# A graph kernel of four layers: the order of TensorE's work in attention, the first of equal rows, and the place of a comparison's operand

**Profiler page.** How to read it: one execution, slowest core, us unless ns; L and a number is a source line. 1 busy time by engine, 2 the same in 40 slices (tenths; PEclk the granted TensorE clock), 3 DMA queues, 4 the chain that set the end, 5 groups by cost and what they waited for, 6 DMA issues and landing times. The chain is left out here.

```text
span 4875.6 us, 30472 instructions
## 1 busy us (share of the span) xinstructions
PE 2345.5 (48%) x8870; PEld 1413.8 (29%) x8870; DVE 2974.1 (61%) x3609; ACT 933.1 (19%) x1345; POOL 3540.1 (73%) x3150
## 2 busy tenths in 40 slices
PE   7810155666477770000342223047766477775652
PEld 3400033433344440000342223012222244443331
DVE  8865066665677764666632222046666599997774
ACT  0011011111244441111000000024444111111110
POOL 8777676662777726777488888877775677777777
PEclk9955555555699995555555555568888678877776
DMA  1034234332244432222122222245543111111100
GB/s 27 10 120 143 36 87 89 82 84 63 88 145 146 145 138 74 64 78 65 32 5 5 5 5 5 5 115 159 156 151 123 32 29 29 31 27 30 27 25 9
DMA packets 348967, 327.80 MB, mean 67 GB/s; under 512 B 223275, under 2 KB 295862, under 8 KB 347596
## 3 DMA queue, kind: packets, MB, share of 16 engines
q1 hardware_dynamic: 85600, 236.67, 13.6%
q0 software_dynamic: 144256, 45.62, 9.8%
q10 hardware_dynamic: 118944, 43.56, 3.7%
HBM read 170.38 MB, written 156.58 MB: 67 GB/s over the span
## 5 line engine op out<-in xcount | busy, mean ns | idle before, releaser
L1353 POOL DMA_INDIRECT sum_table<-e_add_rows,e_add_idx x392 | 654.5, 1670 | 174.8 <-issue 118.3
L534 POOL DMA_INDIRECT d_ring<-g_table,pos x392 | 390.9, 997 | 217.4 <-issue 124.1
L534 POOL DMA_INDIRECT c_ring<-x_table,pos x392 | 397.7, 1015 | 202.5 <-issue 125.6
L534 POOL DMA_INDIRECT b_ring<-h_table,src x392 | 406.3, 1036 | 177.3 <-issue 114.7
L534 POOL DMA_INDIRECT g_ring<-x_table,pos x392 | 410.9, 1048 | 169.7 <-issue 119.1
L344 POOL DMA_INDIRECT x_dst<-in_x,dst x392 | 432.9, 1104 | 129.0 <-issue 129.0
L1889 PE MATMUL g_pX<-w,g_h_T 128*128 128x512 f32 x784 | 440.2, 712 | 173.8 <-DVEq L1746 173.8
L534 POOL DMA_INDIRECT f_ring<-con_table,pos x392 | 417.6, 1065 | 133.4 <-issue 126.5
L1709 POOL DMA_INDIRECT out_x<-g_out_rows,end_index x392 | 425.8, 1086 | 119.5 <-issue 119.5
L1618 PE MATMUL f_pH<-f_T,w2in 128*128 128x448 f32 x672 | 316.8, 617 | 274.2 <-DVE f_T L1510 274.2
L1400 PE MATMUL e_pS<-e_values,e_equal 128*128 128x17 f32 x784 | 168.6, 374 | 416.3 <-DVEq L1373 416.3
(11 more groups left out here) (342 smaller groups left out, 5248.3 us busy)
## 6 DMA issues: line engine op xcount, KB each, us to landing
f_sums<-sum_table ACTq DMA_DIRECT2D x126, 238.0 KB
sum_table<-c_zero SPq DMA_DIRECT2D x39, 715.0 KB, 5.3
g_table<-c_g SPq DMA_DIRECT2D x42, 448.0 KB, 2.4
h_table<-a_xp SPq DMA_DIRECT2D x28, 560.0 KB, 3.5
a_x<-in_x SPq DMA_DIRECT2D x28, 448.0 KB, 6.0
b_h_node<-h_table ACTq DMA_DIRECT2D x28, 448.0 KB, 4.6
b_x_node<-in_x SPq DMA_DIRECT2D x28, 448.0 KB, 3.5
x_table<-b_x_node SPq DMA_DIRECT2D x28, 448.0 KB, 2.5
```

Source lines behind the costliest of these rows:

```text
L534: pool.indirect_dma_start(out=ring[:, t, :], out_offset=None, in_=table, in_offset=bass.IndirectOffsetOnAxis(ap=idx[:, c * C + t:c * C + t ...
L1353: pool.indirect_dma_start(out=g.sums[b], out_offset=bass.IndirectOffsetOnAxis(ap=aidx[:, c % 2, t:t + 1], axis=0), in_=add[:, c % 2, t, :] ...
```

**Old kernel.**

| what | us |
|---|---|
| median of 3 runs (4885.79 to 4892.55) | 4888.4 |
| the profiled execution's own time | 4877.32 |
| its span | 4875.6 |
| busy in the span: POOL, DVE, PE, ACT | 3540.1, 2974.1, 2345.5, 933.1 |
| table stage, first chunk of attention's gathers begins at | 573.28 |
| VectorE's idle time before its first instruction in attention, at 572.71 | 95.75 |
| one chunk of attention in the middle (VectorE's read of the sum carry, 904.69 to 949.17) | 44.5 |
| first gather of the stage after attention | 1223.81 |
| first and last scatter of the symmetric stage begin at | 2414.1, 3186.3 |

**Task.**

```python
h = jnp.maximum(_layernorm(x, axis=-1), 0.0)
# attention: softmax over the edges of each destination, with a loop at each node
h = h @ W
e = jax.nn.leaky_relu((h @ att_src)[src] + (h @ att_dst)[dst], 0.2)
m = jax.ops.segment_max(e, dst, num_segments=N)
ex = jnp.exp(e - m[dst])
alpha = ex / jax.ops.segment_sum(ex, dst, num_segments=N)[dst]
x = x + jax.ops.segment_sum(alpha[:, None] * h[src], dst, num_segments=N) + bias
...
# third layer: sums in both directions
rows, cols = jnp.concatenate([i, j]), jnp.concatenate([j, i])
neighbor_sum = jax.ops.segment_sum(conical[cols], rows, num_segments=N_NODES)
deg = jax.ops.segment_sum(jnp.ones_like(rows, dtype=x.dtype), rows, num_segments=N_NODES)
```

**Modification.** There are three parts. In attention TensorE turns each carry back directly after its turn; the projections move behind that, and VectorE adds the second node chunk's projection later in the chunk. In the symmetric stage each row carries one more column with a power of two that falls from partition to partition; the product sums it over equal rows, and a row is first where the sum is at most twice its own power; the multiplication and the reduction that counted earlier equal rows go, and the comparison has two buffers. In the table stage the high parts of the histogram are compared with a copy of the numbers that lies in PSUM in f32, where it was SBUF in f16. The diff, cut to its core:

```diff
         w = g.norm
+        highs = w.bank[:, Norm.USED:Norm.USED + HIGH]
...
                 nc.vector.tensor_tensor(hoth[:, c % 2], bc_feat(part[:, 1, c * C:(c + 1) * C], HIGH),
-                                        bc_tile(wide[:, 0:HIGH], C), ALU.is_equal)
...
+            nc.vector.tensor_copy(highs, wide_i[:, 0:HIGH])
...
                 less_max(c)
                 if more:
                     w.spread(dve, n)
-                add_x1("n", 2 * c + 1)
-                if more:
                     w.finish(dve, n, hd[:, 1 - c % 2])
                     dve.drain()
                 values(c)
                 if more:
                     dst_scores(c + 1)
+                add_x1("n", 2 * c + 1)
                 sums(c)
                 if c:
                     add_x1("e", c - 1)
...
             pe.wait_ge(made, 1)
-            for k in range(2):
-                quads("n", k)
-                project("n", k)
-            for c in range(EC):
+            quads("n", 0)
+            project("n", 0)
+            quads("n", 1)
+            for c in range(EC):
+                more = c + 1 < EC
                 if c:
                     quads("e", c - 1)
                 mx.turn(pe, c, most[:, C - 1:C])
-                if c:
-                    project("e", c - 1)
                 mx.turn_back(pe, c)
-                if c + 1 < EC:
-                    quads("n", 2 * c + 2)
+                project("n", 2 * c + 1)
                 pe.wait_ge(cum_ready, c + 1)
                 if c:
                     pe.wait_ge(kept, c)
                 nc.tensor.matmul(prow, cum[:, C - 1:C].to_broadcast([P, K1]), g.ident[:], start=True, stop=True).then_inc(cum_rowed, 1)
+                if c:
+                    project("e", c - 1)
+                if more:
+                    quads("n", 2 * c + 2)
                 pe.wait_ge(kept, c + 1)
                 nm.turn(pe, c, run[:, :, C - 1])
-                if c + 1 < EC:
+                nm.turn_back(pe, c)
+                if more:
                     project("n", 2 * c + 2)
-                nm.turn_back(pe, c)
-                if c + 1 < EC:
                     quads("n", 2 * c + 3)
-                    project("n", 2 * c + 3)
             quads("e", EC - 1)
             project("e", EC - 1)
...
-        eq, eqb = sb("equal", [P, C, P]), sb("equal_before", [P, C, P])
-        val, add = sb("values", [P, 2, C, CW]), sb("add_rows", [P, 2, C, CW])
+        eq = sb("equal", [P, 2, C, P])
+        val, add = sb("values", [P, 2, C, CW + 1]), sb("add_rows", [P, 2, C, CW])
+        power_i, power, twice = sb("power_i", [P, 1], i32), sb("power", [P, 1]), sb("twice_power", [P, 1])
         aidx = sb("add_idx", [P, 2, C], i32)
-        rank, shift = sb("rank", [P, C]), sb("shift", [P, C])
+        first, shift = sb("first", [P, C]), sb("shift", [P, C])
         pB = ctx.enter_context(nc.psum_tensor("e_pB", [P, C * P], f32))
         pS = ctx.enter_context(nc.psum_tensor("e_pS", [P, 512], f32))
-        val_ready, spread, eq_ready, summed, add_ready, idx_ready = (
-            S(x) for x in ("val_ready", "spread", "eq_ready", "summed", "add_ready", "idx_ready"))
+        sums = pS[:, 0:C * (CW + 1)].rearrange("p (t w) -> p t w", w=CW + 1)
...
+            nc.gpsimd.iota(power_i[:], pattern=[[0, 1]], base=(127 + 63) << 23, channel_multiplier=-(1 << 23)).then_inc(powers, 1)
...
+            dve.wait_ge(powers, 1)
+            nc.vector.tensor_copy(power[:], power_i[:].bitcast(f32))
+            dve.drain()
+            nc.vector.tensor_scalar(twice[:], power[:], 2.0, None, ALU.mult)
+            for a in range(2):
+                nc.vector.tensor_copy(val[:, a, :, CW], power[:, 0:1].to_broadcast([P, C]))
...
                 dve.wait_ge(spread, c + 1)
-                if c:
-                    dve.wait_ge(summed, c)
-                nc.vector.tensor_tensor(eq[:], pB[:].rearrange("p (t k) -> p t k", k=P), bc_feat(g.posF[:, part(c)], P), ALU.is_equal)
+                nc.vector.tensor_tensor(eq[:, a], pB[:].rearrange("p (t k) -> p t k", k=P), bc_feat(g.posF[:, part(c)], P), ALU.is_equal)
+                nc.vector.tensor_scalar(shift[:], g.posF[:, part(c)], g.trash[:, 0:1], None, ALU.subtract)
                 dve.drain().then_inc(eq_ready, 1)
-                nc.vector.tensor_tensor(eqb[:], eq[:], bc_tile(g.before[:], C), ALU.mult)
-                nc.vector.tensor_scalar(shift[:], g.posF[:, part(c)], g.trash[:, 0:1], None, ALU.subtract)
-                dve.drain()
-                nc.vector.tensor_reduce(rank[:], eqb[:], AX.X, ALU.add)
-                dve.drain()
-                nc.vector.scalar_tensor_tensor(out=shift[:], in0=rank[:], scalar=0.0, in1=shift[:], op0=ALU.is_equal, op1=ALU.mult)
...
+                dve.wait_ge(summed, c + 1)
+                nc.vector.tensor_scalar(first[:], sums[:, :, CW], twice[:, 0:1], None, ALU.is_le)
+                dve.drain().then_inc(sums_read, 1)
+                nc.vector.tensor_tensor(shift[:], first[:], shift[:], ALU.mult)
...
                     pe.wait_ge(add_ready, c)
+                    pe.wait_ge(sums_read, c)
                 for t in range(C):
-                    last = nc.tensor.matmul(pS[:, t * CW:(t + 1) * CW], eq[:, t, :], val[:, c % 2, t, :], start=True, stop=True)
+                    last = nc.tensor.matmul(sums[:, t, :], eq[:, c % 2, t, :], val[:, c % 2, t, :], start=True, stop=True)
                 last.then_inc(summed, 1)
...
+                act.wait_ge(sums_read, c + 1)
+                nc.scalar.copy(add[:, c % 2], sums[:, :, 0:CW]).then_inc(add_ready, 1)
```

More of the change, by code:

```diff
@@ L354, in hot_high @@
                 nc.vector.tensor_tensor(hoth[:, c % 2], bc_feat(part[:, 1, c * C:(c + 1) * C], HIGH),
-                                        bc_tile(wide[:, 0:HIGH], C), ALU.is_equal)
+                                        bc_tile(highs, C), ALU.is_equal)
             def hot_low(n):
@@ L1322, in stage_symmetric @@
         SW = lambda name: g.lasting(f"e_{name}")
-        eq, eqb = sb("equal", [P, C, P]), sb("equal_before", [P, C, P])
-        val, add = sb("values", [P, 2, C, CW]), sb("add_rows", [P, 2, C, CW])
+        eq = sb("equal", [P, 2, C, P])
+        val, add = sb("values", [P, 2, C, CW + 1]), sb("add_rows", [P, 2, C, CW])
+        power_i, power, twice = sb("power_i", [P, 1], i32), sb("power", [P, 1]), sb("twice_power", [P, 1])
         aidx = sb("add_idx", [P, 2, C], i32)
-        rank, shift = sb("rank", [P, C]), sb("shift", [P, C])
+        first, shift = sb("first", [P, C]), sb("shift", [P, C])
         pB = ctx.enter_context(nc.psum_tensor("e_pB", [P, C * P], f32))
         pS = ctx.enter_context(nc.psum_tensor("e_pS", [P, 512], f32))
-        val_ready, spread, eq_ready, summed, add_ready, idx_ready = (
-            S(x) for x in ("val_ready", "spread", "eq_ready", "summed", "add_ready", "idx_ready"))
+        sums = pS[:, 0:C * (CW + 1)].rearrange("p (t w) -> p t w", w=CW + 1)
+        powers, val_ready, spread, eq_ready, summed, sums_read, add_ready, idx_ready = (
+            S(x) for x in ("powers", "val_ready", "spread", "eq_ready", "summed", "sums_read", "add_ready", "idx_ready"))
         R = len(g.sums)
@@ L1408, in _ @@
                     wait_added(act, c - 2)
-                nc.scalar.copy(add[:, c % 2].rearrange("p t w -> p (t w)"), pS[:, 0:C * CW]).then_inc(add_ready, 1)
+                act.wait_ge(sums_read, c + 1)
+                nc.scalar.copy(add[:, c % 2], sums[:, :, 0:CW]).then_inc(add_ready, 1)
 def sum_back(nc, dve, g, car, fil, c, out):
```

**Outcome.** Run time went down by 3.1%.

The changed kernel takes 4737.1 us (median of 4 runs, 4732.2 to 4747.1) against 4890.5 us before (4885.8 to 4892.9): a ratio of 0.969, 95% interval 0.9672 to 0.9709, 153 us less. The profiled executions took 4877.3 us, less than every timed run of before, and 4732.2 us, so the two spans, 4875.6 and 4730.4 us, differ by only 145.2 us. That difference splits by stage as follows; each stretch runs between starts of indirect transfers on GpSimd, or to VectorE's first instruction where the symmetric stage begins. "Gather" is a transfer that reads rows by index, "scatter" one that adds rows to a table by index.

A forecast was written before the change was run, and what follows sets the result against it. GpSimd, with 392 indirect transfers in each of the three touched stages, was taken to set the pace. 4888 - 85 - 30 - 46 + 2 = 4729 us; predicted 4730 us, 8 times in 10 between 4700 and 4770 us.

The forecast's parts named there:

- Attention: Attention stage: VectorE no longer waits for late carries, GpSimd's 37.2 us a chunk becomes the limit; 85 us gained together.
- release waits: Attention's gathers: GpSimd's waits for VectorE's ring release, counted as gained, 53 us.
- tail: End of attention, after its last gather: shrinks from 73.9 to about 42 us, 32 us gained.
- Table stage: Table stage: with high parts in PSUM, gathers beside the comparison take their neighbours' time, 14 x 2.1 = 30 us gained.
- Symmetric stage: Symmetric stage: without the multiplication that ranks equal rows, held scatters fall from 5.11 to 1.55 us, 13 x 3.56 = 46 us.
- Finding first rows from the sums: Symmetric stage, first chunk: the sum read for "first" adds about 1 us; the forecast's sum has + 2.
- The way to the other side: Attention: new TensorE order puts a further projection before each carry, 200 us, ending near 5012 us; slower by over 0.2%: 0.02.
- Stages that were not touched: Stage after attention, fourth stage and the rest: forecast difference 0 us each.

**Why the prediction was right, and where its terms were off.**

The kernel became 153 us faster where 158 were forecast, and the main cause is the same in all three stages: GpSimd, which issues 392 indirect transfers in each and sets the pace, is held up less. About half, 74 of the 145 us between the two profiled executions, comes from attention, where VectorE no longer waits for carries and so releases GpSimd's buffers in time; 42 come from the symmetric stage and 30 from the table stage, where a long instruction of VectorE with two SBUF inputs held a transfer in almost every chunk; one of them is gone and the other reads one input from PSUM. The other 8 of the 153 us between the medians are placed in no stage, as each kernel was profiled in one execution only.

**Attention: right in mechanism, 11 us too large.** The forecast was that VectorE would no longer wait some 13 us a chunk for carries that TensorE turned back behind a projection, that only the part which held GpSimd up would count, 53 us of waits for released buffers (release waits), and that a shorter tail, from attention's last gather to the next stage's first, would add 32. The waits of VectorE for the two carries fell from 167.1 us in all to 5.9, and a new wait for a root took 12.6: 149 us less idle time. But VectorE then waited 70.9 us more for gathered rows than the first chunk demands, where before it was 0.9, so about 79 us were left to gain, and the stage became 74.1 us shorter.

That the spare time is real was shown by putting one projection back ahead of either carry: VectorE waited 60 us more for the maximum's carry, or 65 more for the sum's, and the kernel stayed at 4735.9 and 4737.3 us, against 4737.1. With both at once it took 4775.7 us, because 111 us of added waits exceed the 71 to spare.

The measured 74.1 us fell short of 85 in two places. The stretch of the gathers gained 45.1 us and not 53: the step that failed is that all of the release waits were counted as gained. Each of the nine holds the usual 0.3 us between two gathers, which stays, 2.7 us together. And three pauses of GpSimd, 2.2 to 2.3 us each beyond the usual 0.3, showed in the changed kernel, of which the kernel before shows less than 0.8 us in all: another 6 us. The tail gained 29 us and not 32; the forecast had set what would be left of its 73.9 us of waiting at 42, without working it out, and 44.9 were measured.

The timeline of the changed kernel around the first of those pauses, and of the kernel before around the gather that has the second:

```profile
690.52 0.94 POOL L536 DMA_INDIRECT b_ring<-h_table,src  x1 [0.30 <-issue]
694.00 0.94 POOL L536 DMA_INDIRECT b_ring<-h_table,src  x1 [2.54 <-issue]
```

```profile
889.85 0.94 POOL L534 DMA_INDIRECT b_ring<-h_table,src  x1 [6.62 <-DVEq L672]
891.43 0.94 POOL L534 DMA_INDIRECT b_ring<-h_table,src  x1 [0.64 <-issue]
```

The traces let one tell where the pauses were before. In the changed kernel they stand ahead of attention's 114th, 226th and 338th gather. In the kernel before, the 226th and 338th come right behind release waits of 6.6 and 6.7 us, with 0.64 us in front of them. With both turns back late, the same two come behind release waits of 2.6 us, again with 0.64, while the 114th, with no such wait ahead, has a pause of 4.9 us. So two of the three very likely passed within the waits; why the kernel before has only 0.38 us at the 114th is open. No run was made for it.

**Table stage: right in mechanism, the size in part by luck.** The forecast was that the comparison of the high parts, read from PSUM, would no longer hold one gather in each of 14 chunks, 14 x 2.1 = 30 us. Attention's first gather came 30.0 us earlier. Two errors cancel in this. In the kernel before, 13 gathers were held and not 14, since the eleventh comparison fell into a pause of GpSimd, and they took 3.1 to 3.8 us, 3.49 on average, where the changed kernel's take 0.94: the group became 33.1 us cheaper. A pause of GpSimd in this stage took 6.6 us in the changed kernel and 3.3 before, which gave 3 us back. With the same copy of the numbers in SBUF, in the same type, the gathers beside the comparisons took 3.1 to 3.8 us again in place of 0.94, and the kernel 4770.0 us, 33 more. So it is the place of the operand, and not its type or the instruction's length, which stayed 3.0 us.

**Symmetric stage: right, 4 us too large.** The forecast was that without the 3.9 us multiplication of two SBUF tiles 13 held scatters would each fall from 5.11 to 1.55 us, 46 us. The stretch of the scatters became 42.4 us shorter. The term was mis-sized because I took one scatter as each of the 13: in the kernel before, ten took 5.1 us and three 3.6 to 4.1, which gives 42. With a comparison of 3.88 us on two SBUF inputs added to the changed kernel, scatters took 655.0 us again in place of 612.1 and the kernel 4784.1 us; with one of the same 3.88 us whose first input was in PSUM, 612.9 us and 4742.3. The removal of VectorE's work in itself gave nothing. Finding first rows from the sums was to cost about 1 us ahead of the first scatter (the forecast's sum has 2 for it); that stretch took 23.0 us in place of 23.5.

The Trainium skill states the rule that bears on both stages in "SBUF — State Buffer", section "Who interferes with whom": a VectorE instruction with two SBUF inputs contends with a GpSimd instruction that reads SBUF, the second to issue is blocked fully, and one with at most one SBUF input outside the two-port modes does not contend. If an indirect transfer, whose indices lie in SBUF, counts as one that reads SBUF, it is blocked by the first kind and not by the second. The traces agree with that: a scatter took 4.84 us beside two SBUF inputs and 1.55 us beside one. The same section also reports an earlier probe in which a `tensor_tensor` did not stall a DMA, and infers that generating descriptors needs only the write side; for the indirect transfers of this kernel, which two SBUF inputs did hold, the measurement decides. The same section says that a VectorE reduction never contends on this chip; the trace of the kernel before agrees, since beside the 3.88 us reduction of that stage a scatter took its usual 1.55 us:

```profile
2482.12 3.88 DVE L1377 TENSOR_REDUCE e_rank<-e_equal_before 128x28 f32<-128x3584 f32 x1
2483.62 1.55 POOL L1353 DMA_INDIRECT sum_table<-e_add_rows,e_add_idx  x1 [0.30 <-issue]
```

**The way to the other side** was that further projections would come ahead of both carries, for 200 us. It did not occur: TensorE turned each carry back first. The runs that put one projection ahead show also that the price was set too high, since VectorE's time to spare takes up the first 71 us.

**Stages that were not touched** moved by +3.4, -4.6 and +3.0 us, 1.8 us in sum, which the forecast took as zero. Their cause was not looked for.

**What to carry to other kernels.**

When an engine that is not the limit waits on the path of a chunk, compare its chunk with the limiting engine's: here VectorE's idle time for carries and root fell by 149 us and 74 us were gained, since most of the rest turned into waits for gathered rows. And where GpSimd's indirect transfers set the pace, look at which of its instructions are long and what VectorE runs beside them: one input of a comparison moved to PSUM, with VectorE's own time unchanged, gave 30 us. An instruction removed from an engine that is waiting hundreds of microseconds can still be worth 42 us by what it held on another.

**What the runs showed of the hardware that was not expected.**

GpSimd pauses with nothing to wait for, by count and not by time. In attention of the changed kernel it is 2.54 us before the gather at 694.0 us, and 2.6 and 2.5 us at 847.9 and 1001.7: the stage's 114th, 226th and 338th gather. In the table stage of the same execution it is 3.2, 6.6 and 3.3 us at 169.2, 326.6 and 470.6 us, before the 114th, 227th and 340th. In all eight kernels traced here the table stage has its three pauses at the same three gathers, from 3.1 to 7.5 us long. In no trace does the scatter stage, whose 392 transfers take 1.55 us each, show such a pause. No run was made to find what they are.

A held transfer is not merely finished late: the scatter that began 0.47 us into the comparison ended 1.43 us after it, as if nearly all of its 1.55 us came afterwards. The held gathers of the table stage ended 0.8 to 0.9 us after the comparison, where a free one takes 0.94. And VectorE's short instructions of the histogram with one f16 SBUF input (about 0.48 us each) still go with longer gathers in the changed kernel, mostly between 1.01 and 1.28 us where 0.94 is usual. That they cause it was not tested by a run.

The same hold is left in attention. In the changed kernel 26 of its 392 gathers take 1.4 to 2.7 us in place of 0.94, about 36 us in all, and each runs beside one of two long instructions with two SBUF inputs: the scan b_running<-b_decay,b_values of 2.08 us and the addition b_z<-b_z,b_running of 1.79 us. The similarly long product b_values<-b_ring,norm_bank (1.86 us), whose second input lies in PSUM, leaves its gathers at 0.94 us:

```profile
874.46 1.79 DVE L692 TENSOR_TENSOR b_z<-b_z,b_running 128x896 f32<-128x896 f32 x1
874.58 2.51 POOL L536 DMA_INDIRECT b_ring<-h_table,src  x1 [0.30 <-issue]
...
899.50 1.86 DVE L672 TENSOR_TENSOR b_values<-b_ring,norm_bank 128x896 f32<-128x896 f32 x1
899.88 0.94 POOL L536 DMA_INDIRECT b_ring<-h_table,src  x1 [0.30 <-issue]
```

No run moved an input of either.
